# Metaformer kernel: channel variances inverted in compacted form, VectorE scaling from PSUM, picks finished in the next image's main stage

## The chip, the cores and the metric

One core of a Trainium2 chip runs the whole program once. The metric is the device time of one execution in microseconds (us), as the median of several runs.

## The reference

The input `x` has 8 images of 128 channels by 128 x 128 pixels. Two layers follow each other; the change lies in the first.

```python
# layer 0
x = x + _L0_conv_ref(_ln_c(x), ...)      # x is normalised over its 128 channels at each pixel
t = _to_tokens(x)
t = t + _L0_ffn_ref(_ln_t(t), ...)       # 64 experts, each picks its 8 best tokens of an image
# layer 1: the same skeleton with an up-down-sampling convolution and 8 experts per token
def _ln_c(v, eps=1e-6):
    m = jnp.mean(v, axis=1, keepdims=True); s = jnp.var(v, axis=1, keepdims=True)
    return (v - m) / jnp.sqrt(s + eps)
```

`_L0_conv_ref` reduces the normalised image to 16 channels `t`, normalises `t` over the image, makes nine weights per channel and pixel from it, and sums nine shifted copies of the normalised image with these weights. `_L0_ffn_ref` takes logits of all tokens, a softmax over the tokens for each expert, the 8 largest, and gathers those tokens.

## The kernel before, in words

Every engine's program is written by hand, in order, and semaphores join them. Layer 0 is a loop over images `b`; an image has 32 tiles of 4 rows (128 channels x 512 pixels), in 8 quads (`QUADS`). For each image there are two stages.

**Normalise.** For tile `m`, TensorE's `centre` (L657) multiplies by a matrix that subtracts the channel mean, into PSUM. ScalarE copies the result into the padded image `xn` (L808) and squares it (L810). TensorE's `variance` (L664) multiplies the squares by `mean_mat`, so that the variance of each pixel stands in all 128 partitions. ScalarE takes the root into the eight-deep ring `std_ring` (L814, tile name psum_in), VectorE's `invert` takes the reciprocal of all 128 x 512 (L1005), GpSimd's `scale` multiplies `xn` by it (L936), and TensorE's `reduce` (L671) makes the 16 channels `t` seven tiles behind (`T_LAG`). `keep_t` (L822) copies `t` out per quad, `count` (L1014) takes its statistics, and `channel_norm` (from L1022, `BN_AGGR`) ends the stage.

**Main.** TensorE multiplies the stacked parts of `t` by the weights (L709), VectorE multiplies the results with shifted views of `xn` (L1069, L1075), GpSimd adds pairs, and TensorE sums (L719). VectorE adds the input (L1059), TensorE transposes (L738) and takes the logits (L744: two products of 64 columns each, for the two halves of the partitions). ScalarE keeps both. The stage ends with ScalarE's root of the token variances (L892).

**Tail, laid between.** The picks of image `b` are made while image `b + 1` is normalised. VectorE's `tail(b, fill)` holds: reciprocal and splitting of the token deviations into three bf16 parts; SP's `pass_r` sends them to DRAM and back as `r_all`, 6 rows (L578, L584); TensorE's `spread_rstd` (L762) spreads them over the partitions, 16 products; VectorE multiplies the logits by them (L1104, 16 times), takes the maxima (L1111) and their places (L1114), merges the two halves, finds tokens; GpSimd gathers the 8 tokens of each expert; VectorE normalises and weighs the gathered rows (L1141 to L1158). ScalarE takes the exponentials of all logits (L899). VectorE's `fill(first, last)` puts `invert` of so many tiles of the next image at eight places between these steps, and GpSimd's tail does the same with `scale`:

```python
link(v.max(top_half[:], logits[:]))
fill(6, 10)
link(v.max_index(idx_half[:], top_half[:], logits[:]))
```

SP issues the DMAs in its own order: four tiles of `x` (`first`), `pass_r`, then the other 28 tiles, each when `centre` has left its slot.

Of the kernel before, what the change touches and what calls it, by code (L numbers as in the profile page):

```python
# [44 lines left out]
T_LAG, RING = 7, 8  # L45
EXP_AT, ROW_AT = 18, 24
# [81 lines left out]
def metaformer_kernel(nc, x, w1, in_gamma, in_beta, w2, b2, gate_w, gate_b, ew1, ew2,  # L128
# [8 lines left out]
    with ExitStack() as ctx:  # L137
# [231 lines left out]
        with ExitStack() as tmp:  # L369
# [8 lines left out]
            spill = tb("spill", [128, HALF], BF16)  # L378
            r_all = spill[0:6, :]
# [17 lines left out]
            square = [prod[:, 5 + u, :] for u in range(2)]  # L397
            psum_in = tb("psum_in", [128, 2, 4, TILE])
            std_ring = psum_in[:].rearrange("p a k t -> p (a k) t")
# [7 lines left out]
            r_part = [tb(f"r_part{k}", [128, W], BF16) for k in range(3)]  # L407
# [9 lines left out]
            token_eq = prod[0:E0, 7, 0:K0 * 16].rearrange("e (k s) -> e k s", k=K0)  # L417
# [7 lines left out]
            rows = prod[0:E0, 0:2, :].rearrange("e a (k c) -> e (a k) c", c=C)  # L425
            rows_sq = prod[0:E0, 2:4, :].rearrange("e a (k c) -> e (a k) c", c=C)
# [5 lines left out]
            pooled = prod[0:E0, 7, 128:256]  # L432

            centre_ps = bank[0:2]
            var_ps = bank[2:4]
            t_ps = [duo[1][:, u] for u in range(2)]
            rb2_ps = [duo[0][:, u] for u in range(2)]
            mom_ps = [bank[u][:, 0:1] for u in range(2)]
            acc_ps, xT_ps, raw_ps, tf_ps = bank
            turn_ps = duo[0][:, 0, 0:128]  # L440
            pool_ps = duo[0][:, 0, 0:E0]
# [8 lines left out]
            std_kept = nsem("std_kept")  # L450
            rstd_ready = nsem("rstd_ready")
            scaled = nsem("scaled")
# [27 lines left out]
            st_r = [nsem(f"st_r{k}") for k in range(3)]  # L480
# [9 lines left out]
            ld_rows = [nsem(f"ld_rows{k}") for k in range(K0)]  # L490
# [48 lines left out]

            def there(m):  # L540
                return not isinstance(m, int) or 0 <= m < TILES

            def quads(eng, step):


                for q in range(4):
                    step(0, q)
                settle(eng, passed)
                with eng.Fori(1, QUADS - 1) as g:
                    for q in range(4):  # L550
                        step(g, q)
                for m in range(TILES - 4, TILES + 4):
                    step(m // 4, m % 4)

            with nc.Block() as block:
                @block.sync
                def _(sp):
# [15 lines left out]
                    def pass_r(b):  # L573


                        for k in range(3):
                            sp.wait_ge(split_chain, split(b, (3, 5, 6)[k]))
                            sp.dma_start(r_dram[k].rearrange("s t -> (s t)").rearrange("(h w) -> h w", w=W),  # L578
                                         r_part[k][:]).then_inc(st_r[k], 16)
                        for k in range(3):  # L580
                            sp.wait_ge(st_r[k], b * 16 + 16)
                        sp.wait_ge(exp_all, b * 3 + 1)
                        for h in range(2):
                            sp.dma_start(r_all[3 * h:3 * h + 3, :], r_dram[:, h, :]).then_inc(ld_r[h], 16)  # L584

# [39 lines left out]
                    first(0)  # L625
                    for m in range(4, TILES):
                        load_x(0, m)
                    with sp.Fori(0, B - 1) as b:
                        main(b)
                        first(b + 1)  # L630
                        pass_r(b)
                        for m in range(4, TILES):
                            load_x(b + 1, m)
                        settle(sp, passed)
                    main(B - 1)
                    pass_r(B - 1)
# [6 lines left out]
                    for q in st_r:  # L643
                        sp.wait_ge(q, 16 * B)

                @block.tensor
                def _(pe):
                    t = nc.tensor
                    credit(pe, centred, varied, t_done, acc_ready, xT_ready, raw_ready, rb2_ready)
# [10 lines left out]
                    def variance(b, m):  # L660
                        n = b * TILES + m
                        pe.wait_ge(squared, done(n))
                        pe.wait_ge(std_kept, done(n - 2))
                        t.matmul(var_ps[m % 2][:], mean_mat[:], square[m % 2], start=True, stop=True)\  # L664
                         .then_inc(varied, 1)

                    def reduce(b, m):
                        s, q = m // 4, m % 4
                        pe.wait_ge(scaled, done(b * TILES + m))
                        pe.wait_ge(t_kept, done(b * QUADS + s - 2))  # L670
                        t.matmul(t_ps[s % 2][32 * q:32 * q + 32, :], w1rep[:, 0:32], inner(m), start=True, stop=True)\  # L671
                         .then_inc(t_done, 1)

                    def normalise(b, m):

                        if m < TILES:
                            centre(b, m)
                        if 0 <= m - 1 < TILES:
                            variance(b, m - 1)
                        if 0 <= m - T_LAG < TILES:  # L680
                            reduce(b, m - T_LAG)
# [9 lines left out]
                    def main(b):  # L691
# [3 lines left out]
                        def step(g, q):  # L695
# [31 lines left out]
                            unit(2)  # L727
                            add(1)
# [25 lines left out]
                    def spread_rstd(b, n0):  # L754


                        for h in range(2):
                            pe.wait_ge(ld_r[h], b * 16 + 16)
                        pe.wait_ge(split_chain, split(b, SPLITS))
                        for n in range(n0, n0 + 4):  # L760
# [9 lines left out]
                    for m in range(TILES + T_LAG):  # L770
                        normalise(0, m)
                    with pe.Fori(0, B - 1) as b:
                        moments(b)
                        main(b)
                        pe.wait_ge(raw_kept, done(b * pairs + pairs - 1))
                        pe.wait_ge(mul_done, done((b * TILES + TILES) * UNITS - 1))
                        turn_rstd(b)
                        settle(pe, passed)
                        for m in range(TILES + T_LAG):
                            normalise(b + 1, m)  # L780
                            if 3 <= m < 7:
                                spread_rstd(b, 4 * (m - 3))
                        turn_pooled(b)
                    moments(B - 1)
                    main(B - 1)
                    pe.wait_ge(raw_kept, done(B * pairs - 1))
                    pe.wait_ge(mul_done, done(B * TILES * UNITS - 1))
                    turn_rstd(B - 1)
                    for n in range(0, pairs, 4):
                        spread_rstd(B - 1, n)  # L790
# [3 lines left out]
                def _(act):  # L794
# [4 lines left out]
                    def normalise(b, m):  # L799

                        n = b * TILES + m
                        if m == 0:
                            act.wait_ge(mul_done, done(b * TILES * UNITS - 1))
                            act.wait_ge(acc_ready, done(b * TILES - 1))
                            act.wait_ge(border, 1)
                        if m < TILES:
                            act.wait_ge(centred, done(n))
# [1357 lines left out]
```

## Time and profile before

| | us |
|---|---|
| median of 3 runs | 9558.52 (9558.17 to 9562.82) |
| the profiled execution's own time | 9550.42 |
| its span | 9548.8 |
| TensorE busy | 8448.9 (88%) |
| VectorE busy | 7180.0 (75%) |
| ScalarE busy | 4825.3 (51%) |
| GpSimd busy | 3049.4 (32%) |
| mean granted clock of TensorE | 0.921 of 2.4 GHz |

The profiled execution is 8.1 us under the median of the runs. The span counts from the first to the last instruction on the engines. A busy share is a mean over stages that have different limits, so the sections below go by stage. PE is TensorE, DVE VectorE, ACT ScalarE, POOL GpSimd, SP the queue that issues DMAs.

### The profile page before, as it was taken

What the parts mean: (1) busy time and instruction counts of PE and PEld (TensorE: products, weight loads), DVE (VectorE), ACT (ScalarE), POOL (GpSimd) and SP (SyncE); (2) the same over time, 40 slices, a digit from 0 to 9 for tenths busy, and PEclk for the clock granted to TensorE, in tenths of its full rate; (3) what the DMA queues carried; (4) which work ended last, traced back from release to release, by engine and by line L of the source; (5) the groups of instructions that cost most, each with busy time, mean ns of one, the idle gap of its engine ahead of it and who ended that gap; (6) DMA issues with size and microseconds to landing.
All of it is one profiled execution on the core that took longest, in us unless ns stands there. A gap on an engine that the chain in (4) does not pass through costs nothing.

```text
span 9548.8 us, 196305 instructions
## 1 busy us (share of the span) xinstructions
PE 8448.9 (88%) x55984; PEld 4958.0 (52%) x56104; DVE 7180.0 (75%) x15993; ACT 4825.3 (51%) x13746; POOL 3049.4 (32%) x2338
## 2 busy tenths in 40 slices
PE   5978879788797769998998998998998998998999
PEld 1323323233232257656656756755855855854865
DVE  7888888888888726776676686687687677677677
ACT  3445445454444425554564564564565555555555
POOL 3755738466484660130130030031031022022013
PEclk8988889898898859999999998998998998999999
DMA  1423324233242360110010010010010011011000
GB/s 51 123 73 105 94 70 128 65 112 89 78 119 67 96 192 14 41 59 6 35 62 11 23 66 18 15 66 26 9 65 33 0 63 43 0 54 52 1 35 36
DMA packets 612562, 547.94 MB, mean 57 GB/s; under 512 B 55377, under 2 KB 478833, under 8 KB 612017
## 3 DMA queue, kind: packets, MB, share of 16 engines
q1 hardware_dynamic: 570208, 470.45, 16.2%
q10 hardware_dynamic: 36864, 67.13, 1.8%
q0 software_dynamic: 5120, 6.34, 0.2%
q8 instruction: 123, 2.02, 0.1%
q14 instruction: 247, 2.02, 0.1%
HBM read 242.98 MB, written 204.24 MB: 47 GB/s over the span
## 4 chain that ended last, share of the span: by engine, by line
PE 55%; DVE 4%; ACT 1%; issue 1%; DMA 0%; POOL 0%; SPq 0%; DVEq 0%; POOLq 0%
PE duo L1745 18%; PE duo L1610 10%; PE bank L1649 8%; PE bank L1595 5%; PE bank L1733 4%; PE bank L1732 4%; PE bank L1711 2%; DVE stat_all L1900 2%; PE bank L1694 1%; PE duo L1614 1%; ACT dnc L1795 1%; PE bank L1656 1%; PE bank L1702 0%; DVE acc L2130 0%; DMA tok<-img 0%
## 5 line engine op out<-in xcount | busy, mean ns | idle before, releaser
L1872 POOL TENSOR_TENSOR dnc<-dnc 128x1024 f32<-128x1024 f32 x256 | 600.3, 2345 | 5041.9 <-ACT dnc L1852 5041.9
L1745 PE MATMUL duo<-experts,xh 128*128 128x512 f32 x4096 | 1956.0, 617 | 14.0 <-DVE acc L2130 9.6
L1852 ACT ACTIVATE dnc<-duo,gate_std 128x128 f32<-128x128 f32 x4096 | 1168.9, 369 | 771.6 <-PE duo L1745 712.8
L1924 DVE SCALAR_TENSOR_TENSOR act_in<-act_in 128x532 f32<-128x532 f32 x1024 | 730.0, 713 | 671.4 <-ACT act_in L1779 671.4
L1745 PEld LDWEIGHTS duo<-experts,xh 128*128 128x128 f32 x4096 | 738.9, 195 | 864.2 <-issue 595.9
L719 PE MATMUL bank<-psum_in,ident 128*128 128x512 f32 x2048 | 1070.6, 606 | 20.3 <-DVE x L1059 11.9
L1610 PE MATMUL duo<-up_mat,upc 128*128 128x266 f32 x4096 | 1084.4, 393 | 4.2
L2130 DVE SCALAR_TENSOR_TENSOR acc<-duo,gate_std,acc 128x128 f32<-128x128 f32 x3072 | 1059.1, 345 | 24.4
L947 POOL TENSOR_TENSOR psum_in<-prod 128x512 f32<-128x512 f32 x768 | 956.5, 1274 | 253.8 <-DVE prod L1069 253.7
L1069 DVE TENSOR_TENSOR prod<-duo,xn 128x1024 f32<-128x1024 f32 x768 | 893.6, 1218 | 78.1 <-PE duo L709 60.2
L1779 ACT ACTIVATE act_in<-duo,bias_g 128x532 f32<-128x532 f32 x1024 | 721.4, 704 | 407.9 <-PE duo L1610 407.9
L1610 PEld LDWEIGHTS duo<-up_mat,upc 128*128 128x128 f32 x4096 | 762.7, 191 | 200.9 <-ACT upc L1771 66.8
L1005 DVE RECIPROCAL psum_in<-psum_in 128x512 f32<-128x512 f32 x256 | 836.9, 3316 | 38.7 <-ACT psum_in L814 33.6
L1595 PE MATMUL bank<-up_mat,grp 128*128 128x266 f32 x2048 | 628.2, 399 | 256.4 <-DVE grp L1961 256.4
L709 PE MATMUL duo<-stack,wstack 128*128 128x512 bf16 x2184 | 672.7, 393 | 123.9 <-DMA stack<-t_low 83.6
L2130 DVE SCALAR_TENSOR_TENSOR acc<-duo,gate_std,img 128x128 f32<-128x128 f32 x1024 | 355.5, 347 | 433.2 <-PE duo L1745 418.3
L868 ACT ACTIVATE x1T<-bank 128x128 f32<-128x128 f32 x1024 | 269.4, 277 | 695.1 <-PE bank L738 694.9
L1649 PE MATMUL bank<-down_mat,act_in 128*64 128x64 f32 (+1 forms) x16384 | 572.3, 225 | 25.2 <-ACT dnc L1795 22.4
L709 PEld LDWEIGHTS duo<-stack,wstack 128*128 128x128 bf16 x2304 | 188.3, 98 | 750.1 <-DVE prod L1069 452.4
L1649 PEld LDWEIGHTS bank<-down_mat,act_in 128*64 128x64 f32 x16384 | 525.7, 137 | 84.6 <-issue 46.6
L936 POOL TENSOR_TENSOR xn<-xn,psum_in 128x512 f32<-128x512 f32 x256 | 278.7, 1091 | 891.6 <-DVE psum_in L1005 891.4
L1595 PEld LDWEIGHTS bank<-up_mat,grp 128*128 128x128 f32 x2048 | 385.2, 193 | 327.2 <-issue 258.5
(284 smaller groups left out, 14530.3 us busy)
## 6 DMA issues: line engine op xcount, KB each, us to landing
x_res<-in_x SPq DMA_DIRECT2D x384, 256.0 KB, 2.7
xT_dram<-x1T SPq DMA_DIRECT2D x256, 256.0 KB, 2.7
x_dram<-x1T SPq DMA_DIRECT2D x256, 256.0 KB, 3.0
img<-x_dram SPq DMA_DIRECT2D x128, 512.0 KB, 4.0
tok<-img SPq DMA_DIRECT2D x128, 512.0 KB, 3.5
out<-res ACTq DMA_DIRECT2D x256, 256.0 KB, 2.0
x_in<-in_x SPq DMA_DIRECT2D x128, 256.0 KB, 2.6
first_w<-in_L_ffn_weight SPq DMA_DIRECT2D x64, 256.0 KB, 3.0
```

The costliest lines, as they stand in the source:

```text
L709: mm = t.matmul(duo[(d + q) % 2][:, h, :], wstack[:, tap, :], stack[q][:], start=True, stop=True)
L719: mm = t.matmul(acc_ps[:], ident[:], psum_in[:, q1 % 2, k, :], start=(k == 0), stop=(k == 3))
L947: g_.tensor_tensor(psum_in[:, p, k, :], prod[:, 2 * k, :], prod[:, 2 * k + 1, :], ALU.add)\
L1005: v.reciprocal(std_ring[:, m % RING, :], std_ring[:, m % RING, :]).then_inc(rstd_ready, 1)
L1069: v.tensor_tensor(prod[:, 2 * k:2 * k + 2, :].rearrange("p a (h w) -> p a h w", w=W), duo[(d + q) % 2][:].rearrange("p a (h w) -> p a h w" ...
L1595: t.matmul(up1_ps[c % 2][:, 0:UPN], grp[p][:, c, :], up_mat[:], start=True, stop=True).then_inc(up1_ready, 1)
L1610: mm = t.matmul(up2_ps[bankp][:, m, 0:UPN], upc[p][:, c, m * 128:m * 128 + 128], up_mat[:], start=True, stop=True)
L1649: t.matmul(ps[at:at + COLS, c * 128 + lo:c * 128 + hi], block(q, at), down_mat[:, q, lo:hi], start=(c == 0 and q == 0), stop=False, skip_g ...
L1745: mm = t.matmul(exp_ps[q % 2][:, h, :], xh[p][:, q // ROWS, q % ROWS * 128:q % ROWS * 128 + 128], experts[:, 4 * h:4 * h + 4, :].rearrange ...
L1852: ins = a.activation(ya[k][:, q % ROWS, e - DVE_EXPERTS, :], exp_ps[q % 2][:, e // 4, (e % 4) * 128:(e % 4) * 128 + 128], ACT.Copy, scale= ...
L1924: v.scalar_tensor_tensor(out=z, in0=z, scalar=SLOPE, in1=z, op0=ALU.mult, op1=ALU.max)\
L2130: v.scalar_tensor_tensor(out=acc[k][:, q % ROWS, :], in0=exp_ps[q % 2][:, e // 4, (e % 4) * 128:(e % 4) * 128 + 128], scalar=gate_std[p][: ...
```

## The change

- The variance product gets only 32 columns of `mean_mat`, and the four tiles of a quad write the four 32-partition groups of one PSUM bank. One root (`deviate`, L877) and one copy of it hold a quad.
- SP's `compact` (L604) takes one row of each tile (4 x 512) and lays it over 128 partitions x 16; VectorE's `invert` takes one reciprocal of 128 x 16 per quad (L1067); SP's `widen` (L613) brings it back to 4 rows of 512; TensorE's `spread` (L711) makes one product per tile, of 4 rows, that puts the tile's row into all 128 partitions of PSUM; VectorE's `scale` multiplies `xn` by it straight from PSUM (L1072). GpSimd's multiplications are gone. ScalarE's copies of the centred tile into `xn` stay.
- `reduce` (L718) makes the four products of a quad together, two quads behind.
- VectorE's `fill(s)` now stands for the quad step `normalise(b + 1, s)`: `count(s - 3)`, `scale(s - 1)`, `invert(s)`.
- The exponentials, the two row steps (`spread_rows`, `weigh_rows`), `pass_sum`, and the turn of the pooled rows move into the first quad of the next image's main stage.
- Several buffers change places: `r_part` lies in `t_mid`, `rows` in `spill`, and the exponentials overwrite `logits`.

```diff
--- before.py
+++ after.py
+                    def variance(b, s):
+                        pe.wait_ge(squared, done(b * TILES + 4 * s + 3))
+                        pe.wait_ge(std_kept, done(b * QUADS + s - 1))
+                        for q in range(4):
+                            mm = t.matmul(var_ps[32 * q:32 * q + 32, :], mean_mat[:, 0:32], square[q],
+                                          start=True, stop=True)
+                        mm.then_inc(varied, 1)
...
+                    def spread(b, s, q):
+                        n = b * TILES + 4 * s + q
+                        pe.wait_ge(mv_rstd[s % 2], times(b, s))
+                        pe.wait_ge(scaled, done(n - 2))
+                        t.matmul(spread_ps[q % 2][:], ident[0:4, q:q + 1].to_broadcast([4, 128]), rstd4[s % 2], start=True, stop=True)\
+                         .then_inc(spread_ready, 1)
...
+                    def compact(b, s):
+                        sp.wait_ge(std_kept, done(b * QUADS + s))
...
+                        sp.dma_start(std_c[s % 2][:], std4[s % 2][0:128:32, :].rearrange("q (a f) -> q a f", f=TILE // 32))\
+                          .then_inc(mv_std[s % 2], 16)
+                    def widen(b, s):
+                        sp.wait_ge(rstd_ready, done(b * QUADS + s))
...
+                        sp.dma_start(rstd4[s % 2].rearrange("q (a f) -> q a f", f=TILE // 32), std_c[s % 2][:])\
+                          .then_inc(mv_rstd[s % 2], 16)
+                    def feed(b, before):
+                        first(b)
+                        for s in range(QUADS):
+                            for m in range(4 * s + 4, min(4 * s + 8, TILES)):
+                                load_x(b, m)
+                            if s == 0 and before is not None:
+                                keep_r(before)
+                            compact(b, s)
+                            if s == 0 and before is not None:
+                                read_r(before)
+                            widen(b, s)
...
-                    def scale(b, first, last):
-                        for m in range(first, last):
-                            pool.wait_ge(rstd_ready, done(b * TILES + m))
-                            g_.tensor_tensor(inner(m), inner(m), grid(std_ring[:, m % RING, :]), ALU.mult)\
-                              .then_inc(scaled, 1)
...
-                            v.reciprocal(std_ring[:, m % RING, :], std_ring[:, m % RING, :]).then_inc(rstd_ready, 1)
...
+                    def invert(b, s):
+                        dve.wait_ge(mv_std[s % 2], times(b, s))
+                        v.reciprocal(std_c[s % 2][:], std_c[s % 2][:]).then_inc(rstd_ready, 1)
+                    def scale(b, s):
+                        for m in range(4 * s, 4 * s + 4):
+                            dve.wait_ge(spread_ready, done(b * TILES + m))
+                            v.tensor_tensor(inner(m), inner(m), grid(spread_ps[m % 2][:]), ALU.mult).then_inc(scaled, 1)
...
                         link(v.max(top_half[:], logits[:]))
-                        fill(6, 10)
+                        fill(4)
                         settle(dve, passed)
                         link(v.max_index(idx_half[:], top_half[:], logits[:]))
...
+                            if late is not None and first_quad(g):
+                                if q == 2:
+                                    spread_rows(late)
+                                if q == 3:
+                                    weigh_rows(late)
...
+                            if late is not None and first_quad(g) and q == 0:
+                                exponentials(late)
```

**The order of work at three places.** TensorE, normalise stage of the image loop, one full turn without the products of `spread_rstd`; the turn of before is one tile (`prod` holds the squares, `psum_in` the roots and their inverses, `x_in` and `x_res` the loaded tiles). Before:

```order
L657 MATMUL bank<-x_in,center 128x512 [waits squared,ld_x1]
L662 REGISTER_ALU
L664 MATMUL bank<-prod,mean_mat 128x512 [waits std_kept,squared]
L671 MATMUL duo<-xn,w1rep 32x512 [waits t_kept,scaled]
L657 MATMUL bank<-x_res,center 128x512 [waits squared,ld_x2]
L662 REGISTER_ALU
L664 MATMUL bank<-prod,mean_mat 128x512 [waits std_kept,squared]
L671 MATMUL duo<-xn,w1rep 32x512 [waits t_kept,scaled]
```

Now, a quad from `reduce` on (two centre products stand ahead):

```order
L718 MATMUL bank<-xn,w1rep 32x512 [waits t_kept,scaled]
L718 MATMUL bank<-xn,w1rep 32x512 x3
L693 REGISTER_ALU [waits ld_x2]
L694 MATMUL duo<-x_res,center 128x512 [waits squared]
L693 REGISTER_ALU [waits ld_x3]
L694 MATMUL duo<-x_res,center 128x512 [waits squared]
L711 MATMUL duo<-psum_in,ident 128x512 [waits scaled,mv_rstd1] x2
L698 REGISTER_ALU
L699 REGISTER_ALU [waits squared]
L701 MATMUL bank<-prod,mean_mat 32x512 [waits std_kept]
L701 MATMUL bank<-prod,mean_mat 32x512 x3
L711 MATMUL duo<-psum_in,ident 128x512 [waits scaled,mv_rstd1] x2
```

Where a tile had its own 128-column variance product and one 32-column product, a quad now has four centre products, four 32-column products of `reduce` together, four of `variance` together, and four `spread` products in two pairs around the latter.

VectorE, tail of the image loop, from the maxima (`MAX`) to their places (`MAX_INDEX`). Before:

```order
L1005 RECIPROCAL psum_in<-psum_in 128x512 [waits std_kept]
L1111 MAX top_half<-logits 128x8 [waits normed]
L109 ISA
L1004 REGISTER_ALU [waits pick_chain]
L1005 RECIPROCAL psum_in<-psum_in 128x512 [waits std_kept]
L1004 REGISTER_ALU
L1005 RECIPROCAL psum_in<-psum_in 128x512 [waits std_kept]
L1004 REGISTER_ALU
L1005 RECIPROCAL psum_in<-psum_in 128x512 [waits std_kept]
L1004 REGISTER_ALU
L1005 RECIPROCAL psum_in<-psum_in 128x512 [waits std_kept]
L1114 MAX_INDEX idx_half<-top_half,logits 128x8
```

Now, right behind `MAX` (L1189) and the row that follows it:

```order
L1084 BN_STATS t_stats<-t_all 128x6 [waits t_kept]
L1071 REGISTER_ALU
L1072 TENSOR_TENSOR xn<-xn,duo 128x4x128 [waits spread_ready]
L1071 REGISTER_ALU
L1072 TENSOR_TENSOR xn<-xn,duo 128x4x128 [waits spread_ready]
L1071 REGISTER_ALU
L1072 TENSOR_TENSOR xn<-xn,duo 128x4x128 [waits spread_ready]
L1071 REGISTER_ALU
L1072 TENSOR_TENSOR xn<-xn,duo 128x4x128 [waits spread_ready]
L1066 ISA
L1067 RECIPROCAL std_c<-std_c 128x16 [waits mv_std0]
L1192 MAX_INDEX idx_half<-top_half,logits 128x8
```

Four reciprocals of 128 x 512 became one statistic, four multiplications that wait for `spread`, and one reciprocal of 128 x 16 that waits for `compact`; they stand behind the maxima and ahead of the places.

SP, normalise stage of the image loop, between the loads of two quads (`L575` loads a tile of `x`). Now:

```order
L575 DMA x_res<-in_x 128x512
L599 REGISTER_ALU
L602 ISA [waits std_kept]
L604 DMA std_c<-psum_in 128x1x16 [waits mv_rstd0]
L613 DMA psum_in<-std_c 4x32x16 [waits rstd_ready,spread_ready]
L573 REGISTER_ALU
L575 ISA [waits centred]
```

The two small DMAs stand in the one queue with the loads; the loads of a quad are issued behind the `widen` of the quad before.

## Rows read from the trace of the kernel before

**Rows 1.** Windows: the four first stages (columns: engine busy us, granted clock, DMA share).

```profile
75.00:190.80 115.80, 98.16 (x188) 26.95 (x188) 109.42 (x44) 60.04 (x106) 34.93 (x32) 0.88 0.20 59
190.80:432.10 241.30, 217.79 (x725) 90.08 (x740) 200.86 (x247) 115.77 (x586) 199.17 (x160) 0.96 0.42 119
432.10:594.20 162.10, 121.07 (x210) 31.59 (x210) 151.16 (x92) 68.24 (x111) 44.62 (x44) 0.79 0.19 56
594.20:837.90 243.70, 219.21 (x725) 90.30 (x740) 200.88 (x247) 115.87 (x586) 199.18 (x160) 0.95 0.41 118
```

**Rows 2.** Sources, whole run: first and last start of the stages' boundary instructions, and reciprocals.

```profile
L1022 DVE BATCH_NORM_AGGREGATE t_mv<-t_stats x8: 371/372/372, 190.8 to 3029.9; 128x2 f32<-128x48 f32 x8
...
L892 ACT ACTIVATE prod<-var_all,eps x8: 401/401/402, 432.1 to 3271.2; 128x128 f32<-128x128 f32 x8
...
L1005 DVE RECIPROCAL psum_in<-psum_in x256: 3293/3295/3354, 80.4 to 3021.8; 128x512 f32<-128x512 f32 x128
...
L1005 DVE RECIPROCAL psum_in<-psum_in x32: 3293/3296/3353, 439.7 to 586.1; 128x512 f32<-128x512 f32 x32
```

**Rows 3.** Waits, 440 to 605: us in total, times, longest.

```profile
POOL xn L936 <- DVE psum_in L1005: 109.4, 28, 21.5
```

**Rows 4.** Groups by shape, 430 to 640: busy us, mean ns, idle before.

```profile
L814 ACT ACTIVATE psum_in<-bank,eps 128x512 f32<-128x512 f32 x32 | 22.1, 690 | 3.7 <-PE bank L664 3.7
...
L1104 DVE TENSOR_TENSOR logits<-logits,duo 128x512 f32<-128x512 f32 x16 | 10.0, 673 | 0.5 <-PE duo L762 0.3
...
L1114 DVE FIND_INDEX8 idx_half<-top_half,logits 128x8 uint32<-128x8200 f32 x1 | 8.7, 8687 | 0.0
L1111 DVE MAX8 top_half<-logits 128x8 f32<-128x8200 f32 x1 | 8.6, 8646 | 0.0
...
L1014 DVE BATCH_NORM_STATS2 t_stats<-t_all 128x6 f32<-128x512 f32 x8 | 5.1, 646 | 2.7 <-ACT t_all L822 2.7
```

**Rows 5.** Timeline, TensorE at full clock: start us, us, instruction.

```profile
310.44 1.08 PE L744 MATMUL bank<-x,gateT 128*64 128x512 f32 x4
311.45 1.04 PE L709 MATMUL duo<-stack,wstack 128*128 128x512 bf16 x4
...
440.44 1.02 PE L657 MATMUL bank<-x_res,center 128*128 128x512 f32 x2
...
441.30 1.02 PE L664 MATMUL bank<-prod,mean_mat 128*128 128x512 f32 x2
...
542.36 1.05 PE L671 MATMUL duo<-xn,w1rep 128*32 128x512 f32 x2
543.34 1.12 PE L657 MATMUL bank<-x_res,center 128*128 128x512 f32 x2
```

**Rows 6.** Timeline, DMA issues on SP and the products that waited for them.

```profile
604.92 0.59 SPq L596 DMA_DIRECT2D stack<-t_low  x1
...
607.28 1.49 PE L709 MATMUL duo<-stack,wstack 128*128 128x512 bf16 x3 [10.96 <-DMA stack<-t_low]
...
439.11 0.57 SPq L584 DMA_DIRECT2D spill<-r_dram  x2
...
444.15 0.60 PE L762 MATMUL duo<-spill,sel 6*128 6x512 bf16 x2 [1.84 <-DMA spill<-r_dram]
```

**Rows 7.** The page's DMA queues: packets, MB, share of 16 engines.

```profile
q1 hardware_dynamic: 570208, 470.45, 16.2%
```

**Rows 8.** Window in which products of 6 rows lie between the others.

```profile
455.00:470.00 15.00, 13.68 (x19) 3.18 (x18) 14.50 (x12) 4.92 (x9) 2.56 (x3) 0.50 0.18 52
```

**Rows 9.** Windows, VectorE alone: the eight-row picking work, two pieces.

```profile
538.89:543.79 4.90, 4.80 (x5) 1.00 0.37 104
550.98:555.87 4.89, 4.57 (x8) 1.00 0.02 5
```

**Rows 10.** ScalarE: the exponential, and a later wait at the main stage's start.

```profile
L899 ACT ACTIVATE spill<-logits,least x1: 7122/7122/7122, 515.9 to 515.9; 128x8192 bf16<-128x8192 f32 x1
...
614.78 0.60 ACT L842 ACTIVATE t_high<-bank 128x512 bf16<-128x512 f32 x1 [11.13 <-DMA stack<-t_low]
```

More of the change, by code:

```diff
@@ new lines, in normalise, with rate @@
+                    def normalise(b, before):
+                        for s in range(QUADS + 2):
+                            def rate(k):
+                                if before is not None and s in (2, 3):
+                                    spread_rstd(before, 8 * (s - 2) + 2 * k, 2)
+                            if s < QUADS:
+                                centre(b, 4 * s)
+                                centre(b, 4 * s + 1)
+                            if s == 0 and before is not None:
+                                turn_rstd(before)
+                            rate(0)
+                            if 0 <= s - 2:
+                                reduce(b, s - 2)
+                            rate(1)
+                            if s < QUADS:
+                                centre(b, 4 * s + 2)
+                                centre(b, 4 * s + 3)
+                            rate(2)
+                            if 0 <= s - 1 < QUADS:
+                                spread(b, s - 1, 0)
+                                spread(b, s - 1, 1)
+                            rate(3)
+                            if s < QUADS:
+                                variance(b, s)
+                            if 0 <= s - 1 < QUADS:
+                                spread(b, s - 1, 2)
+                                spread(b, s - 1, 3)
@@ L727, in step @@
                             unit(2)
+                            if late is not None and first_quad(g) and q == 3:
+                                turn_pooled(late)
                             add(1)
@@ new lines, in normalise @@
+                    def normalise(b):
+                        act.wait_ge(mul_done, done(b * TILES * UNITS - 1))
+                        act.wait_ge(acc_ready, done(b * TILES - 1))
+                        act.wait_ge(border, 1)
+                        for s in range(QUADS + 2):
+                            if s < QUADS:
+                                centre(b, 4 * s)
+                                centre(b, 4 * s + 1)
+                            if 0 <= s - 2:
+                                keep_t(b, s - 2)
+                            if s < QUADS:
+                                centre(b, 4 * s + 2)
+                                centre(b, 4 * s + 3)
+                            if s < QUADS:
+                                deviate(b, s)
@@ L1081, in step @@
                                 rest(b, g + 1)
+                            if late is not None and first_quad(g) and q == 3:
+                                keep_pooled(late)
                         quads(dve, step)
```

321 lines of the change are left out of this document (151 added, 170 removed).

## The prediction

> **What bounds the kernel now.** I read the windows by stage first, then the waits inside the stage that the change rebuilds, then the rows of single instructions. The normalise stage of image 0 lasts 115.8 us, that of image 1, with the picks of image 0 between, 162.1, and a main stage 241.3 to 243.7 [rows 1]. The starts of the boundary instructions show that this repeats: the statistics' merge comes every 405.6 us ((3029.9 - 190.8) / 7), so seven later images cost what image 1 costs [rows 2]. In the normalise stage VectorE is busy 151.2 of 162.1 us, TensorE 121.1 at a granted clock of 0.79, ScalarE 68.2, GpSimd 44.6 [rows 1]. So VectorE sets the pace, and one instruction is two thirds of it: 32 reciprocals of 3.295 us, 105.4 us [rows 2]. The waits agree: GpSimd sat idle 109.4 us for those reciprocals [rows 3]. In the main stage TensorE is busy 90% and VectorE 82% [rows 1]; the change puts work there.
>
> **What goes from VectorE and GpSimd.** 32 reciprocals become 8 of 16 columns, about 0.25 us each (a 32nd of the columns of 3.3 us is 0.1, the rest a fixed part): 105.4 less 2. Added are 32 multiplications with one source in PSUM; the nearest row is the product of logits with PSUM, 0.673 us [rows 4], so 21.5. The row work of the picks, 4.80 and 4.57 us, leaves the stage [rows 9]. VectorE falls from 151 to about 61 us and bounds the stage no more, except around its two long instructions. GpSimd's multiplications went beside the reciprocals; their going gives nothing by itself. ScalarE makes 24 roots fewer and stays far below.
>
> **What a quad costs on TensorE.** A full fp32 product of 512 columns comes every 0.86 us at full clock (440.44 to 441.30), and one that follows a 32-column product 0.98 behind it [rows 5], so a change of shape costs 0.12. A quad now has 4 centre and 4 spread products, 8 x 0.86 = 6.9; the spread has only 4 rows but streams as many columns. Its 4 variance and 4 reduce products write separate partition groups. The nearest row is the pair of logit products: 4 instructions, two products in two halves, and the next product 1.01 us after the first, where one after the other would be 1.72 [rows 5]. The bounds for four are 0.9 and 3.4; I take 1.0, as the pair shows that groups run side by side. Sum: 6.9 + 2.0 + 4 x 0.12 = 9.4 us a quad.
>
> **The chain that is added.** A quad's root goes out by DMA, is inverted, comes back by DMA, and is spread before the next root is taken, since two spread products stand ahead of the next variance. What is queued behind: on SP the next loads, which have a quad's lead; on VectorE the picks. A DMA trip is bounded by a stack load, 2.4 us from issue (604.92) to the product that waits for it (607.28), and by the read of `r_all`, 5.0 us (439.11 to 444.15) [rows 6]. I take 3.2, nearer to the stack load, since both lie in SBUF, but in pieces of 64 bytes. The chain is then 2 x 3.2, root 0.69 [rows 4], reciprocal 0.25, two spreads 1.7, variance 1.1, hand-overs 0.5: 10.7 us.
>
> The Trainium skill speaks against this trip: by DMA: Bandwidth & Descriptors, section "Why a DMA increments its semaphore by 16 and not by 1", the number of engines is the largest up to 16 that divides the slowest dimension of both sides, which is 4 here, so 32 pieces on each of four engines. At the 43 ns a packet of this trace (16.2% of 16 x 9548.8 us over 570208 packets [rows 7]) that rule makes a trip 2.4 + 1.0 = 3.4 us, the block 0.4 longer, and the sum some 25 us higher; no run so far shows it.
>
> **The clock.** TensorE was granted 0.79 in this stage [rows 1], and between 455 and 470, with products of 6 rows and short pauses between the full ones, only 0.50 although it was busy 13.68 of 15 us [rows 8]. The new spread products have 4 rows. 9.4 us at 0.79 are 11.9; the chain, with its 2.8 us of TensorE so slowed, 11.4. I take 12.0 us a block; the bounds are 9.4 (full clock, short trips) and 18 (half clock throughout).
>
> **The stage's ends.** The first reciprocal stands 7.6 us behind the last root of the main stage (439.7, 432.1) [rows 2]; a quad's root needs three more tiles, 2.6; the read of `r_all` now stands in the SP queue ahead of the first `widen`, 2 more: 12.2. After the last root come two trips 6.4, reciprocal 0.25, four spreads by turns with their multiplications 3.7, the last 0.7, reduce 1.1, copy 0.6, statistic 0.65 [rows 4], hand-overs 0.6: 14.0.
>
> **The picks between.** Four multiplications wait behind MAX8 (8.65 us), and four behind FIND_INDEX8 (8.69) [rows 4]. From the last multiplication of a quad to that of the next VectorE then needs 8.65 + 0.65 + 0.7 + 3 x 0.93 + 0.25 + 0.5 = 13.5 us, 1.5 over a block, twice: 3. For the 16 logit multiplications (0.67 each [rows 4]) with their products, and the merge of the candidates, 2.5 more. Together 5.5. The stage is then 12.2 + 7 x 12.0 + 5.5 + 14.0 = 115.7 us, 46.4 less than 162.1.
>
> Image 0 has no picks: its first reciprocal is at 80.4 [rows 2], 5.4 behind the stage's start, plus 4.3 for three tiles at the clock of a start, then 84 and 14: 107.7 against 115.8, so 8.1 less.
>
> **What the main stage gets.** The row work of 4.80 + 4.57 us [rows 9], a copy of 0.2 and 0.5 of hand-overs stand in VectorE's third and fourth tile, ahead of multiplications for which TensorE waits: both are near full there, so all of it, 10.1, lies on the path. TensorE pauses twice for 5 us, and I add 2 for the clock: 12. The exponential, 7.12 us and a table load [rows 10], fits where ScalarE sits idle 11.13 us for a stack DMA [rows 10] and costs nothing; were that cover gone, up to 8.4 us an image, 59 in all. The last image's tail stays uncovered as before. Layer 1 is untouched.
>
> **The sum.** 7 x (115.7 - 162.1 + 12) = -240.8, less 8.1: -249. The profiled execution took 9550.4 us by its own time (span 9548.8), so 9301; the runs' median stands 8.1 above it: about 9310. About 0.2%, 19 us, is what a measurement of this kernel can tell from no change.
>
> **Rivals.**
> - *Full clock and short trips.* For it: where full products follow each other the pitch is 0.86 [rows 5]. A block is 9.4, TensorE's bound; the picks then stick out more, 4.1 x 2 + 3.3 = 11.5; the end is 12.4. The stage is 12.2 + 65.8 + 11.5 + 12.4 = 101.9, image 0 9.7 + 65.8 + 12.4 = 87.9, the main stage gets 10. Sum -379, median 9180.
> - *Long trips*, 5.0 us as the read of `r_all`: chain 14.3, with the clock 15.6; the picks vanish in it. The stage is 12.2 + 109.2 + 17.6 = 139, image 0 136.5. Sum 7 x (139 - 162.1 + 12) + 20.7 = -57, median 9502. *Column groups one after the other* would give nearly the same: 14.2 us a quad on TensorE, some 15.5 with the clock, median 9485. Against the first speaks that both ends lie in SBUF, against the second the pair of rows 5.
> - *Slower: the half clock holds through the whole stage*, because the short-row spreads and the waits for them break every stretch of full products. Its place is TensorE's block: 8 x 1.72 + 2 x 1.9 + 0.5, about 18. The stage is 12.2 + 126 + 2 + 18 = about 160 (2 for starting at half clock), image 0 155; with 12 in the main stage the sum is 7 x (160 - 162.1 + 12) + 39 = +108, median 9667. For it speaks the 0.50 of rows 8; against it that centre, reduce and centre now stand together, 9 us of 128-row products at half clock, and the clock is full in rows 5. It decides the sign from a block of 16.4 us on: each us of block is 7 x 8 = 56 us, and 249 / 56 = 4.4 over my 12.0.
> - *Not what it says*: "no copies by ScalarE" is not so against this kernel, its copies stay; the order shows the other parts as described. Only a side remark for the time.
>
> **How the numbers follow.** Forecast 0.56 (9220 to 9430), full clock and short trips 0.17, long trips or serial groups 0.14, half clock 0.10, something that cancels to nothing 0.03. The range takes the forecast, the long trips, and the full clock to 15 us under its value: 9165 to 9505. Faster by over 0.2%: 0.56 + 0.17 + 0.14 = 0.87; within 0.03; slower 0.10.
>
> **What would show it.** In the profile after: 64 compact reciprocals under 0.4 us and 256 multiplications from PSUM near 0.67; roots every 12 us; a trip of 3.2 from root to reciprocal's start; four 32-column products in about 1 us; granted clock of the stage near 0.8; merges of statistics every 371 us in place of 405.6; two VectorE pieces near 4.8 us early in each main stage with TensorE idle beside them. I am wrong where trips last 5 us, where variance and reduce take over 3 us, or where the stage's clock is 0.5.

## The result, and the profile after

The changed kernel takes 9458.81 us (median of four runs, 9453.19 to 9464.2) against 9558.35 us in the same session: ratio 0.9897, 95% interval 0.9883 to 0.9911. That is 99.5 us less, where 249 were forecast. The sign is as forecast and the time lies in the range; the size is two fifths of the forecast. The profiled executions differ by 86.3 us (spans 9548.8 and 9462.5), so the other 13 lie between single executions; stages are compared by the profiles.

The windows come first, with the same columns as [rows 1]; stages are cut as there, from the root of the token variances to the merge of the channel statistics:

```profile
75.00:184.80 109.80, 100.60 (x252) 28.83 (x252) 30.18 (x53) 46.55 (x82) 0.00 (x0) 0.76 0.23 64
184.80:424.87 240.07, 220.03 (x740) 89.96 (x740) 200.47 (x247) 116.19 (x585) 199.13 (x160) 0.96 0.41 120
424.87:562.15 137.28, 123.98 (x273) 34.85 (x273) 60.23 (x88) 44.61 (x81) 9.15 (x11) 0.65 0.25 67
562.15:817.80 255.65, 222.87 (x741) 91.50 (x741) 211.81 (x259) 125.90 (x592) 199.82 (x161) 0.94 0.39 113
```

Against [rows 1] VectorE fell from 151.2 to 60.2 us in image 1's stage, and TensorE, 124 busy of 137, took its place as the bound, as forecast. But its clock fell too, from 0.79 to 0.65, and the stage is 137.3 us where 115.7 were forecast. Image 0's stage, 109.8, and the main stage, 255.7, came out near their forecasts (107.7, and 243.7 + 12).

The groups by shape of that stage show what the quad's work costs (423 to 562; columns as in [rows 4]):

```profile
L711 PE MATMUL duo<-psum_in,ident 4*128 4x512 f32 x64 | 46.3, 863 | 6.1 <-DVE xn L1072 3.6 <-DMA psum_in<-std_c 2.4
L694 PE MATMUL duo<-x_in,center 128*128 128x512 f32 x32 | 28.7, 1041 | 5.9 <-DMA x_in<-in_x 5.8
L1072 DVE TENSOR_TENSOR xn<-xn,duo 128x512 f32<-128x512 f32 x32 | 21.6, 687 | 39.3 <-PE duo L711 39.3
...
L1067 DVE RECIPROCAL std_c<-std_c 128x16 f32<-128x16 f32 x8 | 2.0, 248 | 7.6 <-DMA std_c<-psum_in 7.6
```

The compact reciprocals cost 2.0 us and the 32 multiplications from PSUM 21.6, both as forecast. TensorE waited 2.4 us in all for the DMA in front of the spreads (L711), and VectorE 39.3 for TensorE: the chain is mostly hidden, TensorE is not.

The timeline holds two sizes that the forecast had bounded (start us, us, instruction, idle before):

```profile
105.64 1.06 PE L701 MATMUL bank<-prod,mean_mat 128*32 128x512 f32 x8
...
106.64 1.98 PE L711 MATMUL duo<-psum_in,ident 4*128 4x512 f32 x4
...
107.63 0.56 SPq L604 DMA_DIRECT2D std_c<-psum_in  x1
...
109.50 0.25 DVE L1067 RECIPROCAL std_c<-std_c 128x16 f32<-128x16 f32 x1 [0.15 <-DMA std_c<-psum_in]
...
548.55 0.57 SPq L613 DMA_DIRECT2D psum_in<-std_c  x1
...
550.72 7.19 PE L711 MATMUL duo<-psum_in,ident 4*128 4x512 f32 x8 [0.50 <-DMA psum_in<-std_c]
```

The four variance products keep TensorE for 1.0 us at full clock (105.64 to 106.64): the column groups run side by side, as taken. The trip out lasts 1.9 us (107.63 to 109.50), the trip back 2.2 (548.55 to 550.72), both under the lower bound of 2.4 and far from the 3.2 that I took. The rule cited in the prediction (the Trainium skill, DMA: Bandwidth & Descriptors, "Why a DMA increments its semaphore by 16 and not by 1") may well give the number of engines; the 3.4 us that I worked out with it is not borne out. The fixed part of about 2.0 us that the same page's "Anatomy of one DMA — SWDGE (gpsimd) path" gives, for transfers that GpSimd issues, is near the measured trips, which SyncE's queue issued.

What is wrong shows in windows of TensorE's clock in image 1's stage, and in one of image 0's:

```profile
120.00:140.00 20.00, 20.00 (x51) 6.02 (x51) 4.97 (x9) 9.75 (x19) 0.00 (x0) 0.77 0.32 84
...
445.00:460.00 15.00, 15.00 (x31) 3.50 (x30) 4.85 (x9) 3.46 (x6) 0.00 (x0) 0.50 0.19 55
460.00:495.00 35.00, 33.77 (x65) 9.61 (x64) 13.97 (x25) 8.48 (x15) 0.00 (x0) 0.55 0.17 46
```

Between 445 and 460 TensorE is busy every microsecond, and is granted 0.50, its lower level, 1.2 GHz. A pause of 1.95 us, for the trip back, ends at 442.87, and the clock does not rise again in the 15 us of work behind it. In image 0, from 100 to 140, there is no pause at all, and the clock is below 1 all the same. The roots (L877) of image 1 start at 436.65, 448.17, 467.17, 490.08, 503.78, 519.63, 533.53 and 544.84: blocks of 11.5, 19.0, 22.9, 13.7, 15.9, 13.9 and 11.3 us, where 12.0 were forecast. The two longest also hold the 16 logit products of 6 rows.

### The profile page after: what moved, and what is told of

Its sections match the earlier page's. It is cut to its first block, busy times and chain, and to the rows that moved or that the text cites. A ratio compares the mean times of both kernels' runs of the same rounds, so it can differ in the third digit from the quotient of the medians.

```text
span 9462.5 us, 196627 instructions
## 1 busy us (share of the span) xinstructions
PE 8498.1 (90%) x56616; PEld 4996.1 (53%) x56616; DVE 6537.2 (69%) x16057; ACT 4710.7 (50%) x13554; POOL 2769.9 (29%) x2082
## 4 chain that ended last, share of the span: by engine, by line
PE 55%; DVE 4%; issue 1%; ACT 1%; DMA 0%; POOL 0%; SPq 0%; DVEq 0%; POOLq 0%
PE duo L1834 18%; PE duo L1699 10%; PE bank L1738 8%; PE bank L1684 5%; PE bank L1822 4%; PE bank L1821 4%; PE bank L1800 2%; DVE stat_all L1989 2%; PE bank L1783 1%; PE duo L1703 1%; ACT dnc L1884 1%; PE bank L1745 1%; PE bank L1791 0%; DVE acc L2219 0%; SPq L1631 0%
## 5 line engine op out<-in xcount | busy, mean ns | idle before, releaser
L779 PE MATMUL duo<-stack,wstack 128*128 128x512 bf16 x2304 | 704.4, 395 | 107.6 <-DMA stack<-t_low 69.9
L789 PEld LDWEIGHTS bank<-psum_in,ident 128*128 128x128 f32 x2048 | 379.1, 194 | 343.0 <-issue 206.4
L1860 ACT ACTIVATE upc<-bank 128x266 f32<-128x266 f32 x1024 | 395.5, 386 | 305.3 <-PE bank L1684 298.6
```

Of the source, the lines that this page charges most:

```text
L779: mm = t.matmul(duo[(d + q) % 2][:, h, :], wstack[:, tap, :], stack[q][:], start=True, stop=True)
L789: mm = t.matmul(acc_ps[:], ident[:], psum_in[:, q1 % 2, k, :], start=(k == 0), stop=(k == 3))
```

## The experiments

Theory A: few-row products hold the clock down, so the stage is long because spreads of 4 rows (and logit products of 6) stand in it. Theory B: the pauses around the picks bring the clock down. Theory C: the chain with its trips sets the blocks. All times below are of runs; "stage" is the mean over images 1 to 7 of the time from the token root to the merge, in the one profiled execution.

| kernel | median us | ratio to before, 95% | stage | image 1's clock |
|---|---|---|---|---|
| before | 9558 | | 162.5 | 0.79 |
| changed: spreads 4 rows, logit products 6 | 9458.81 | 0.9883 to 0.9911 | 138.0 | 0.65 |
| spreads of 32 rows | 9414.72, one run | | 132.4 | 0.69 |
| spreads of 64 rows | 9374.65, one run | | 126.4 | 0.81 |
| spreads of 128 rows | 9256.37 | 0.9668 to 0.9701 | 110.6 | 0.93 |
| logit products of 128 rows alone | 9388.51 | 0.9805 to 0.9838 | 126.8 | 0.74 |
| both of 128 rows, logits from a table | 9241.65 | 0.9653 to 0.9686 | 108.7 | 0.93 |
| both of 128 rows, whole computation | 9240.54 | 0.9656 to 0.9688 | 108.9 | 0.90 |
| short search | 9415.43 | 0.9835 to 0.9868 | 130.8 | 0.73 |
| short search, spreads of 128 rows | 9165.87 | 0.9573 to 0.9605 | 101.1 | 0.95 |
| two-hop trips | 9533.38 | 0.9965 to 0.9984 | 147.5 | 0.65 |
| two-hop trips, spreads of 128 rows | 9412.11 | 0.9833 to 0.9866 | 127.8 | 0.88 |

The stages of one run are not all alike, above all where the clock is low: the 64-row run has stages from 119.6 to 132.6 us and a clock of 0.81 in image 1, where images 2 to 7 have 0.74 to 0.80; the short search has 0.73 in image 1 and 0.66 to 0.69 in the others. The ten runs with two-hop trips spread from 9515 to 9554 us.

### Spreads of 128 rows

The values are the same: rows 4 to 127 of the moving operand are zeroed once, and the identity's column is zero there.

```
-  t.matmul(spread_ps[q % 2][:], ident[0:4, q:q + 1].to_broadcast([4, 128]), rstd4[s % 2], ...)
+  t.matmul(spread_ps[q % 2][:], ident[0:128, q:q + 1].to_broadcast([128, 128]),
+           psum_in[0:128, 0, 2 + s % 2, :], ...)
...
+  v.memset(psum_in[:, 0, 2:4, :], 0.0).then_inc(border, 1)
```

> The spread products get 128 rows in place of 4 (the other 124 weights are zero, the data beside the four rows are finite), with the same number, order and waits. Theory A: TensorE's clock is lost to the products of few rows. Then in the normalise stage of image 1 the granted clock rises from 0.65 to 0.85 or more, its 139 us fall to 110-125, a block without logit products lasts 9.6 instead of 11.3 to 15, image 0's stage falls by 5 to 12 us, and the time falls by 100 to 200 us against the changed kernel (9459), to 9260-9360. Theory B: the clock is lost to pauses in which TensorE waits for DMA or VectorE. Then nothing moves: clock 0.65, 139 us, time within 15 us of 9459, as rows cost no time of their own in either.

Measured: 9256.37 us, 202 less than the changed kernel and 4 under the range expected of theory A, for work that adds nothing to the result. The number of instructions, their columns and their order are the same. Its windows, the first one that of image 0 shown above, the other three the first stages:

```profile
120.00:140.00 20.00, 20.00 (x74) 6.77 (x71) 7.80 (x13) 11.08 (x21) 0.00 (x0) 1.00 0.39 117
...
75.00:161.40 86.40, 77.64 (x252) 25.37 (x252) 31.54 (x53) 45.55 (x82) 0.00 (x0) 0.93 0.27 81
161.40:402.20 240.80, 219.37 (x725) 90.04 (x740) 200.58 (x247) 116.31 (x585) 199.20 (x160) 0.96 0.42 119
402.20:509.24 107.04, 86.40 (x273) 28.03 (x273) 60.42 (x89) 43.40 (x81) 9.14 (x11) 0.93 0.30 86
```

Between 120 and 140 TensorE is busy 20.00 of 20.00 us in both kernels: granted 0.77 with 4 rows, 1.00 with 128. Theory B has no pause to work with there, and falls as the main cause. The Trainium skill (TensorE: Matmul & The Clock Gate, Part 1) says the clock follows how busy TensorE has recently been; busy time alone doesn't tell these two windows apart, the number of rows does. (The profile models the ends of products, so gaps too short to show could lie between them; the run with 32 rows, below, bears on that.) Blocks of image 0 last 9.26 us (roots at 102.49, 111.75, 121.01), near the 9.4 that the prediction counted for a quad at full clock.

### Spreads of 32 and of 64 rows

The same edit with 32, and with 64, in place of 128.

> As the run with 128 rows, with 32. Theory A as a matter of degree (the more rows, the more it counts): between the changed kernel and the run with 128 rows, 9380-9450. Theory A as a threshold above 32: as the changed kernel, 9459. Theory B: 9459.

> As the run with 128 rows, with 64. By degree: about half way between 4 and 128 rows, clock of image 1's stage 0.75. A threshold under 64: as 128 rows. Theory B: 9459.

Measured: 9414.72 and 9374.65 us, one run each. With 4, 32, 64 and 128 rows the time is 9459, 9415, 9375, 9256 and the stage 138.0, 132.4, 126.4, 110.6: by degrees, and more than half of the gain comes between 64 and 128.

Image 0, which has neither picks nor logit products beside it, behaves otherwise. Its stage lasts 109.8, 92.8, 94.7 and 86.4 us, and with 32 rows the window from above is at full clock already:

```profile
120.00:140.00 20.00, 20.00 (x67) 6.18 (x65) 7.51 (x13) 11.09 (x21) 0.00 (x0) 1.00 0.39 116
```

Its blocks last 9.65 us there (roots at 112.56, 122.20, 131.85), against 9.26 with 128 rows, and the clock is full in both. The 0.39 is the price of shape: a spread of fewer than 128 rows differs in shape from the centre products beside it, and a pair of centre products in front of it takes 1.91 us (126.89 to 128.80) where it takes 1.82 in front of a 128-row spread (125.51 to 127.33). Over 64 blocks I estimate this at 25 of the 202 us. Spreads of 4 rows change shape as often as spreads of 32, in the same order and with the same waits, so neither the changes of shape nor short gaps that come with them explain the 0.77. How the chip weighs rows these runs don't show, nor why 32 rows keep the clock full in image 0 and not in the stages with picks.

### Logit products of 128 rows

This leaves out the token weights: the products read a stored table, so the logits are scaled by other numbers.

```
-  t.matmul(rb2_ps[n % 2], sel6[:], r_all[:, n * TILE:n * TILE + TILE],
+  t.matmul(rb2_ps[n % 2], wstack[:, 0, :], wstack[:, 0:4, :].rearrange("p k c -> p (k c)"),
```

> The changed kernel, but the 16 products of the previous image's token weights read 128 rows of a stored table in place of the 6 rows of r_all; the 4-row spreads stay. Left out: the token weights (the logits are scaled by the table's numbers instead). Theory A (each product of few rows holds the clock down, those of 6 rows too): the two blocks that hold these products, 19.0 and 22.9 us now, come near the 11 to 14 us of the others, so 5 to 15 us per image less over 7 images, 9350 to 9425. Rival A2 (only the spreads hold it down, the 6-row products are just more work in a stretch at half clock): nothing changes, 9450 to 9465.

> Spreads of 128 rows and logit products of 128 rows together. Left out: the token weights, as in the run before. With 128-row spreads the blocks with logit products were already 11.6 and 12.5 us at full clock, so what is left to gain is small: theory A 9225 to 9256 (under 5 us per image); if the 6-row products still cost the clock in the blocks behind them, where the search's pauses stand, 9180 to 9225.

Measured: alone 9388.51, 70 us less; with 128-row spreads 9241.65, 15 less than those spreads alone. So 16 short products of 6 rows cost 11.2 us an image where the spreads have 4 rows, and 1.9 where they have 128 (stages 138.0 to 126.8; 110.6 to 108.7). In the window that holds the first of them, of the run with 4-row spreads, the clock is no longer 0.50 throughout:

```profile
446.00:461.00 15.00, 15.00 (x36) 4.11 (x34) 5.07 (x9) 4.43 (x9) 0.00 (x0) 0.61 0.15 45
461.00:496.00 35.00, 32.38 (x93) 9.83 (x92) 25.53 (x30) 12.82 (x24) 0.00 (x0) 0.84 0.28 77
```

Rival A2, only the spreads count, falls. The two kinds together cost 29.3 us a stage (138.0 to 108.7).

### A short search

MAX8 and FIND_INDEX8 read 512 of the 8200 columns; the search of the others is left out.

```
-  link(v.max(top_half[:], logits[:]))
+  link(v.max(top_half[:], logits[:, 0:512]))
```

(and `max_index` likewise)

> The changed kernel, but both searches (MAX8 and FIND_INDEX8) read 512 of the 8200 columns, 0.6 us each in place of 8.65. Left out: the search of the other columns. At the end of the program both are exposed: 16.2 us. In the stages of images 1 to 7: if TensorE at half clock is the limit and covers the pauses, 0 to 3 us per image, 9420 to 9443; if the pauses still delay the blocks, 8 to 16 us per image, 9330 to 9387.

> Spreads of 128 rows, and both searches over 512 of the 8200 columns. Left out: the search of the other columns. 16.2 us at the end of the program, and per image the pauses of 3.65 and 3.57 us with what the two blocks of 15.5 us have beyond 9.2: theory A (TensorE at full clock is the limit, the pauses stand in its path and lower the clock once more) 7.2 to 12.6 us per image, 9150 to 9190; if the pauses were hidden, 9240.

Measured: 43.4 us less with 4-row spreads, 90.5 less with 128. Less the 16.2 us at the end of the program that is 3.9 and 10.6 us an image; by stages of the profile 7.2 and 9.5. The first falls between what was expected of the two cases (9420 to 9443 and 9330 to 9387). At full clock the search stands plainly in TensorE's way, here in the timeline of the 128-row kernel:

```profile
465.41 8.69 DVE L1193 FIND_INDEX8 idx_half<-top_half,logits 128x8 uint32<-128x8200 f32 x1
...
476.25 3.63 PE L711 MATMUL duo<-psum_in,ident 128*128 128x512 f32 x4 [3.57 <-DVE xn L1073]
```

At the lower clock TensorE's blocks are long enough to cover part of it. So the pauses are a real term, but a smaller one than the rows.

### Trips in two hops

Each of the two small copies goes through a scratch tile, which makes the chain root, copy, reciprocal, copy, spread longer by one trip each way.

```
-  sp.dma_start(std_c[s % 2][:], std4[s % 2][0:128:32, :]...).then_inc(mv_std[s % 2], 16)
+  sp.dma_start(std_d[s % 2][:], std4[s % 2][0:128:32, :]...).then_inc(mv_x[s % 2], 16)
+  sp.wait_ge(mv_x[s % 2], times(b, s))
+  sp.dma_start(std_c[s % 2][:], std_d[s % 2][:]).then_inc(mv_std[s % 2], 16)
```

(and the way back likewise)

> The changed kernel, with each of the two small copies of a quad made in two hops (through a scratch tile), so that the chain root, copy, reciprocal, copy, spread is 4 us longer at 1.9 to 2.0 us a hop. Theory A (TensorE at a low clock sets the blocks, the chain lies beside it): image 0, whose blocks are 11.3 us, may lose a little, the others nothing or a few us; 9455 to 9500. Theory C (the chain sets the blocks): 8 blocks of 8 images by 4 us, 256 us, 9715.

> The same longer chain, with spreads of 128 rows. At full clock a block is 9.2 us and the chain 9 to 10 us long, in a program order that gives it about one block: the longer chain, of some 13 us, should now be the limit of most blocks, 1.5 to 4 us each in 64 blocks: 9350 to 9510. If the clock alone counts, 9256.

Measured: 9533.38 and 9412.11, so 75 and 156 us more. The first is above theory A's 9500, and far under theory C's 9715: the chain was not wholly hidden, but less than a third of what was added (some 256 us) came through. Image 0's stage grew by 10.7 us at the low clock and by 36.6 at the full one, 4.6 a block. Waits of the 128-row kernel in image 0's stage, with two hops (us in total, times, longest):

```profile
DVE xn L1081 <- PE duo L719: 65.6, 32, 6.9
...
PE duo L719 <- DMA psum_in<-std_d: 23.9, 8, 5.1
```

TensorE waits 23.9 us for the way back, once a quad. Two more trips of 1.9 to 2.2 us are about 4 us a quad, and in image 0 all of that came through, together with a lower clock (0.83 where it was 0.93); these runs don't separate the two. In images 1 to 7 it was 17.2 us a stage (110.6 to 127.8), 2.1 a block. So near full clock the chain stands right behind TensorE as the limit. At the low clock it has more room. Theory C falls for the changed kernel as measured.

### The row work without its data

The deferred row work covers 8 of 128 channels; the rest of that normalising and weighing is left out.

```
-  link(v.tensor_reduce(row_sum[:], rows, AX_X, ALU.add))
+  link(v.tensor_reduce(row_sum[:], rows[:, :, 0:8], AX_X, ALU.add))
```

(and the other operations on `rows` likewise)

> Leaves out most of the gathered rows' normalising and weighing: six VectorE instructions on 8 of 128 channels in place of 128. It prices the row work in the main stage's first quad: by the prediction's term 8 of its 12 us an image, so mains 1 to 7 fall from 255.5 to 246-248 and the time by 50-65 us, as does the last tail by some 7. Rival: the stage's longer time comes from TensorE's clock after its pauses or from the exponential on ScalarE, then mains fall by under 4 us and the time by under 30.

Measured: 9410.59 us (ratio 0.9827 to 0.986), 48 less. The main stages of images 1 to 7 went from 255.6 to 250.6 on average, VectorE's busy time in the first of them from 211.81 to 206.00 (the same window of the run without its data):

```profile
557.68:808.48 250.80, 221.77 (x726) 91.65 (x741) 206.00 (x259) 125.89 (x591) 199.78 (x161) 0.94 0.40 115
```

5.0 us of stage for 5.8 of VectorE: what was taken out lay on the path almost wholly. But it was less than the 8 us expected: the main stages did not reach 246 to 248, nor the time 9394 to 9409, so this run shows 5.0 of the 12.5 us by which the change lengthened a main stage, and not the rest. The spans of the two profiled executions differ by 52.6 us: 35 in these seven main stages, 5.5 behind the last one, where the last image's tail is shorter too, and some 12.6 in the normalise stages (136.2 against 138.0), which the edit doesn't touch; at the low clock they vary from 135.3 to 140.0 us between images of the changed kernel, and I can't assign them.

### Both kinds of products with 128 rows, everything computed

GpSimd zeroes the whole buffer of `r_all` once an image, ahead of the DMA of its six rows, and `sel6` has zero rows below its six.

```
-  r_all = spill[0:6, :].bitcast(BF16)
+  r_all = spill[:, :].bitcast(BF16)
...
+  pool.wait_ge(var_done, done(b * TILES + TILES - 1))
+  settle(pool, passed)
+  g_.memset(spill[:], 0.0).then_inc(spill_zero, 1)
```

> Spreads of 128 rows, and the logit products over 128 rows too, 122 of them zeros that GpSimd writes once per image ahead of the copies of the six rows; every output is computed. It should come near the run in which those products read a table: 9240 to 9250; if the added writing delays the six rows, 9256 to 9290.

Measured: 9240.54 us, ratio 0.9656 to 0.9688 against the kernel before: 316 us less than that in the same session (9556.19), where the changed kernel gives 99.5. It is the fastest version here that computes everything. Its gain over 128-row spreads alone, 16 us, is the 15 of the table run, so the zeroing costs nothing that shows.

## Why the prediction was wrong, by its own steps

- **What bounded the kernel, and what leaves VectorE:** right. VectorE fell from 151.2 to 60.2 us in the stage (61 forecast), compact reciprocals 0.25 us, multiplications 0.687 (0.673 taken).
- **A quad on TensorE, 9.4 us at full clock:** nearly right, with column groups side by side in 1.0 us. The sum counts four changes of shape; between centre products and spreads of few rows there are more, and a block at full clock lasts 9.65 with 32 rows, 9.26 with 128.
- **The chain:** mechanism right, trip mis-sized: 3.2 taken, 1.9 and 2.2 measured. This cost little, since the chain is hidden behind TensorE in either case.
- **Start and end:** the first reciprocal came 14.7 us after the token root (12.2 forecast), the merge 14.0 after the last reciprocal. The forecast's 14.0 were counted from the last root, from which 17.3 were measured. The sum 12.2 + 84 + 5.5 + 14.0 goes from reciprocal to reciprocal, so root and first trip were counted twice at its end; that mistake of some 4 us happened to offset an end slower by 3.3.
- **The clock, and this is the step that failed.** I divided 9.4 by 0.79, the mean clock of a stage of the kernel before, to get 12.0. That clock was an outcome of the work in that stage, whose only few-row products were 16 of 6 rows; the change puts 32 of 4 rows beside them. Image 1's stage was granted 0.65; with spreads of 128 rows it was granted 0.93, and the stage fell from 138.0 to 110.6 us on average. In image 0 the miss is small, blocks of 12.6 us on average ((168.09 - 92.52) / 6).
- **The picks, 5.5 us over seven blocks, is the term of the sum that was mis-sized.** In image 1 first to last reciprocal lasted 108.6 us (439.54 to 548.14). Seven blocks of 12.6 are 88.2, so the picks cost 20.4, not 5.5. Of the 21.6 us by which image 1's stage missed (137.3 against 115.7) that is 14.9; the blocks, as image 0 has them, are 4.2 and the start 2.5. I costed their 16 logit products by their time on the engines, and not by what they and the spreads together do to the clock. The experiments split it: giving those products 128 rows takes 11.2 us off the stage, shortening the search 7.2, each beside 4-row spreads; no run does both there, so that the two add up is not shown. With 128-row spreads a block is at most 15.5 us long, not 22.9.
- **The main stage, +12:** right in size, 243.1 to 255.6 on average over images 1 to 7, 12.5. Of this 5.0 is shown to be row work on the path. That the rest is the same work is argued: VectorE is 10.9 us busier than in [rows 1] (211.81 against 200.88). The exponential (L977, 7.12 us from 569.46) found cover as forecast.
- **The rivals.** The half-clock rival named the true mechanism, "short-row spreads", and placed it at 18 us a block throughout; it holds in two or three blocks of eight (19.0, 22.9). I gave it a chance of 0.10 as a case of its own, where it was a matter of degree. The other half of its reason, the waits for the spreads, is not needed: the clock is 0.77 in a stretch of 20 us without a pause, and 1.00 there with 128 rows. The long-trip rival gives a stage of 139 us, a microsecond from the measured 138.0, by a mechanism that did not occur: trips were 2 us, TensorE waited 2.4 us for them. The length of that one stage alone would have "confirmed" it; image 0's, 109.8 where this rival has 136.5, does not. The rival of serial column groups put 14.2 us of TensorE at 15.5 "with the clock"; at the 0.79 of the main sum it would be 18.0, so its price was not reckoned by the same rule. It did not occur. The full-clock rival came near once the rows were there, but not true: 101.9 forecast for the stage, 110.6 and 108.9 measured at clocks of 0.89 to 0.93, and the 101.1 with the short search leaves out what the rival's 11.5 us for the picks includes.

By profile the normalise stages give 7 x (138.0 - 162.5) = -171 us, the main stages +87, image 0 -6, its main stage -1, and the rest of the program +5: -86, the difference of the spans. Forecast were -325, +84 and -8, together -249. So of the 163 us that are missing by profile, 154 are in the seven stages with both few-row products and picks.

**Open:** how rows enter the clock, and why 32 are enough in image 0 and not beside the picks; whether the short wait for the trip back at 442.87 helps it to fall in image 1; why stages at the low clock differ by up to 5 us between images of the same instructions; and the 13 us by which the difference of medians exceeds that of the profiled executions.

## What to carry to other kernels

Never price a changed TensorE stage with the clock of the stage before: count the rows of its products too. Where a product of few rows must stand in a tight stretch and the other rows of its operands can be zeros, widen it to 128 rows; here it cost one memset and gave 202 us, some 25 of them by sparing changes of shape. And when a total agrees with a rival, read the wait that the rival needs before believing it.

## What the runs showed that I had not expected

- The granted clock depends on the rows of the products even with TensorE busy 20.00 of 20.00 us: 0.77 at 4 rows, 1.00 at 32 and at 128, with the same instructions in the same order; by program time 9459, 9415, 9375 and 9256 us for 4, 32, 64 and 128 rows.
- Few-row products compound: 16 of 6 rows cost 11.2 us of stage beside 4-row spreads, 1.9 beside 128-row ones.
- An 8 KB DMA within SBUF takes 1.9 to 2.2 us from issue to use, less than the 2.4 of a stack load.
